# Group loads issued two groups ahead in twelve transfers instead of one group ahead in twenty-four, and extra matmuls before and between the first score products

## The chip, the cores and the metric

The program runs on the 8 cores of one Trainium2 chip. Each core computes a fixed share of the result; there is no exchange between cores. The metric is the device time, in microseconds, of the slowest core.

## The reference

```python
x = x + attn_a(layernorm(x))   # 32 query heads of width 8, 8 key/value heads, rotary embedding, causal
x = x + ffn(layernorm(x))      # 256 -> 2 x 1024 -> 256, silu(gate) * up
x = x + attn_b(layernorm(x))   # 16 heads of width 16, biases, causal
x = x + ffn(layernorm(x))
# x is (2, 1024, 256) float32
# attn_a: q, k, v = x @ wq, x @ wk, x @ wv; q, k = rope(q), rope(k)
#         softmax(causal(q @ k.T / sqrt(8))) @ v, then @ wo
```

Only the first attention (attn_a) and the little before it are touched by the change.

## The kernel before

Four cores share one batch element. Every core computes the whole first attention and the first feed-forward for its 1024 tokens, and later only its own 256 rows. The change lies in the first attention.

*Data.* Queries and keys are split into three bf16 parts each, and the parts are stored to `scratch_a` in HBM and loaded back as rows: `QT` (a ring of three buffers, one per group of four heads) and `KT` (one slot per group). 48 rows per head half hold the products of parts; three more rows (51 in all) hold the negated row maximum. There are 8 groups (`GROUPS_A`), and the 1024 tokens are two chunks of 512 (`CHUNKS`).

*Per group g.* The order of the pieces on TensorE is written out by `attention_a_plan` as `PLAN_A`, and ScalarE and VectorE follow the same list. The pieces are:
- `S(g, n)`, n = 0 to 39: scores with queries on partitions (lines 1420 and 1425, mask added by line 1400), whose row maximum VectorE takes (line 1025). Units 0 to 11 belong to chunk 0, the rest to chunk 1. The scores go round three PSUM banks (`RING`).
- `M(g, c)`: the negated maxima transposed (line 1476), copied to `mT` by ScalarE (line 746) and put into row 48 on of `QT` by `load_max` (line 530, issued by SyncE).
- `T(g, n)`: transposed scores (line 1445), exponentials on ScalarE (line 753), masks on GpSimd (line 643).
- `V(g, s)`: the weights times the values (line 1461), then `O`: the sums transposed and normalised.

The score units of group g + 1 are spread over the steps of group g, but the spread begins three steps early: `S(g + 1, 0)` comes seven units ahead of `M(g, 1)` and `T(g, 0)`. For example: `S(4, 0)`, ..., `M(3, 1)`, `T(3, 0)`, ..., `T(3, 7)`, `M(4, 0)`, `T(3, 8)`, ..., `S(5, 0)`, ..., `M(4, 1)`, `T(4, 0)`. So one period of the plan goes from `S(g, 0)` to `S(g + 1, 0)`, and holds one group's share of every kind of piece.

*SyncE's queue (SP).* SyncE issues, in this order: the stores and loads of group 0 (chunk 0, counted by `early`, then chunk 1); then for each g: `load_max(g, 0)`, `load(g + 1)` of both chunks, one piece of feed-forward weights (`load_weights(2g)`), `load_max(g, 1)`, another piece (`load_weights(2g + 1)`). `load_max(g, c)` waits until `mT` is copied, and `load_weights(n)` until GpSimd has split piece n - 1. A group's load is 24 transfers, 12 per chunk: 6 of `QT` (line 516), 6 of `KT` (line 520). `load(g)` also waits until the transposed scores of group g - 3 are done, whose `QT` buffer it takes.

*Group 0.* TensorE waits for `early` before the first score unit (line 1483), for `A_LOADED[0]` before unit 12 (line 1410), and for `load_max(0, 0)` before `T(0, 0)` (line 1436).

Of the kernel before, what the change touches and what calls it, by code (L numbers as in the profile page):

```python
# [20 lines left out]
P = 128  # L21
# [6 lines left out]
CHUNKS = TILES // CHUNK  # L28
NT = CHUNK * P
# [9 lines left out]
HG = 4  # L39
# [4 lines left out]
DA, HEADS_A, KV_A = 8, 32, 8  # L44
GROUPS_A = HEADS_A // HG
NQ_A, NQK_A, NV_A = HEADS_A * DA, (HEADS_A + KV_A) * DA, KV_A * DA
ROW_A = PARTS * DA
# [219 lines left out]
def wait(eng, sem, value):  # L267

    if value > 0:
        eng.wait_ge(sem, value)  # L270

def hybrid_layer(nc, x_in, w_qkv_a_in, w_out_a_in, w_qkv_b_in, b_qkv_b_in, w_out_b_in, b_out_b_in,
# [5 lines left out]
    with ExitStack() as ctx:  # L279
# [200 lines left out]
        @block.sync  # L480
        def _(sp):
            for c in range(CHUNKS):
                sp.dma_start(x[:, c * CHUNK:(c + 1) * CHUNK, :],
                             x_rows[:, c * CHUNK:(c + 1) * CHUNK, :]).then_inc(s_x[c], 16)
            sp.dma_start(select[:, :], select_in).then_inc(s_in.own_rows, 16)
            sp.dma_start(mask_rows[:, :], mask_rows_in).then_inc(s_in.own_masks, 16)
            sp.dma_start(mask_cols_f[:, :], mask_cols_in).then_inc(s_in.own_masks, 16)
            sp.dma_start(w_out_a[:, :, :], w_out_a_in.rearrange("(k p) n -> p k n", p=P)).then_inc(s_in.wo_a, 16)
            sp.dma_start(w_qkv_b[:, :, :], w_qkv_b_in.rearrange("(k p) n -> p k n", p=P)).then_inc(s_in.wb, 16)
            sp.dma_start(w_out_b[:, :, :], w_out_b_in.rearrange("(k p) n -> p k n", p=P)).then_inc(s_in.wb, 16)  # L490
            sp.dma_start(bias_v[:, :], b_qkv_b_in[2 * DIM:3 * DIM].partition_broadcast(P)).then_inc(s_in.bias, 16)
            sp.dma_start(bias_out[:, :], b_out_b_in.partition_broadcast(P)).then_inc(s_in.bias, 16)

            def attention_a(s, q):

                rows = scratch_a.rearrange("(b p) t -> p b t", p=P)

                def store(tiles):
                    for u in range(*tiles, 2):
                        wait(sp, q.pt_copied, u + 2)  # L500
                        sp.dma_start(rows[:, :, u * P:(u + 2) * P],
                                     parts_T[:, :, u * P:(u + 2) * P]).then_inc(q.stored, 16)
                    wait(sp, q.stored, 16 * tiles[1] // 2)

                def load(g, chunks):

                    wait(sp, s.st_ready, 2 * STEPS * (g - 2))
                    src = scratch_a[g * HG * ROW_A:(g + 1) * HG * ROW_A, :].rearrange("(a b r) t -> r b a t", a=2, b=2)
                    head = (HEADS_A + g) * ROW_A
                    for c in chunks:  # L510
                        done = aa.early if g + c == 0 else A_LOADED[g % 3]
                        t = slice(c * NT, (c + 1) * NT)
                        for b in range(2):
                            for part, n, row in Q_RUNS_A:
                                row += b * ROWS_A
                                sp.dma_start(QT[row:row + n * DA, g % 3, c, :, :],  # L516
                                             src[part * DA:(part + n) * DA, b, :, t]).then_inc(done, 16)
                            for part, n, row in K_RUNS_A:
                                row += b * ROWS_A
                                sp.dma_start(KT[row:row + n * DA, g, t],  # L520
                                             scratch_a[head + part * DA:head + (part + 1) * DA, t].unsqueeze(0)
                                             .broadcast_to([n, DA, NT])).then_inc(done, 16)

                def load_max(g, c):

                    sp.wait_ge(s.mT_copied, CHUNKS * g + c + 1)
                    n = PARTS * HG // 2 * CHUNK
                    for b in range(2):
                        row = b * ROWS_A + MAX_ROW
                        sp.dma_start(QT[row:row + PARTS, g % 3, c, :, :].rearrange("r a t -> r (a t)"),  # L530
                                     mT[b * n:(b + 1) * n, :]).then_inc(s.m_loaded, 16)

                def load_weights(n):

                    wait(sp, s_in.split_low, n)
                    col = n * NT
                    if col < 2 * KC * INTER:
                        k, col = divmod(col, 2 * INTER)
                        src = w_gate_up_in[k * P:(k + 1) * P, col:col + NT]
                        dst = w_piece[:, :]  # L540
                    else:
                        m = (col - 2 * KC * INTER) // DIM
                        src = w_down_in[m * P:(m + 2) * P, :].rearrange("(m p) n -> p m n", p=P)
                        dst = w_piece[:, :].rearrange("p (m n) -> p m n", m=2)
                    sp.dma_start(dst, src).then_inc(s_in.w_piece, 16)

                store((0, CHUNK))
                sp.wait_ge(s_in.pad, 2)
                load(0, [0])  # L550
                store((CHUNK, TILES))
                load(0, [1])
                for g in range(GROUPS_A):
                    load_max(g, 0)
                    if g < GROUPS_A - 1:
                        load(g + 1, range(CHUNKS))
                    if g < W_GROUPS:
                        load_weights(W_EACH * g)
                    load_max(g, 1)
                    if g < W_GROUPS:  # L560
                        load_weights(W_EACH * g + 1)
                    if g == 1:
                        sp.dma_start(bias_cols[:, :, :].rearrange("p s f -> p (s f)"),
                                     b_qkv_b_in[0:2 * DIM].rearrange("(f p) -> p f", p=P),
                                     allow_slow_non_contiguous=True).then_inc(s_in.bias, 16)

            attention_a(aa, qa)
            for t in range(OWN_TILES):

                wait(sp, FFN[1].x_added, t + 1)  # L570
                sp.dma_start(out_rows[:, t, :], x_own[:, t, :]).then_inc(s_out.stored, 16)
            sp.wait_ge(s_out.stored, 16 * OWN_TILES)
# [749 lines left out]
        def _(pe):  # L1322
# [55 lines left out]
            def attention_a(s, q):  # L1378
# [27 lines left out]
                def scores(g, n):  # L1406
                    i, half, heads, k0, w = UNITS[n]
                    if g == 0 and n == UNITS_OF_CHUNK[1][0]:

                        wait(pe, A_LOADED[0], 16 * LOADS_A)  # L1410
                    if g > 0 and n == 0:

                        wait(pe, A_LOADED[g % 3], 16 * LOADS_A * (CHUNKS * (g // 3 + 1) - (g % 3 == 0)))
                    bank = turn("S", g, n)
                    rows = slice(heads[0] % 2 * ROWS_A, heads[0] % 2 * ROWS_A + MAX_ROW)
                    diagonal = k0 + w == (i + 1) * P
                    before = w - P if diagonal else w
                    for x0, h in enumerate(heads):
                        if before:
                            last = nc.tensor.matmul(PS[:, bank, x0 * w:x0 * w + before],  # L1420
                                                    QT[rows, g % 3, i // CHUNK, h // 2, i % CHUNK * P:(i % CHUNK + 1) * P],
                                                    KT[rows, g, k0:k0 + before], start=True, stop=True)
                    if diagonal:
                        for x0, h in enumerate(heads):
                            nc.tensor.matmul(PS[:, bank, x0 * w + before:(x0 + 1) * w],  # L1425
                                             QT[rows, g % 3, i // CHUNK, h // 2, i % CHUNK * P:(i % CHUNK + 1) * P],
                                             KT[rows, g, k0 + before:k0 + w], start=(x0 == 0), stop=False)
                        last = add_mask(bank, heads[0] % 2, len(heads), w)
                    last.then_inc(s.s_ready, 1)
# [48 lines left out]
                                        ident_b[:, :]).then_inc(s.mT_ready, 1)  # L1478

                wait(pe, q.pt_copied, TILES - 1)
                pe.wait_ge(s_in.tables, 11)
                wait(pe, s.early, 16 * LOADS_A)
                for what, g, n in PLAN_A:
                    if what == "S":
                        scores(g, n)
                    elif what == "T":
                        scores_T(g, n // 2, n % 2)
                    elif what == "V":
                        weigh(g, n)  # L1490
# [352 lines left out]
```

## Time and profile before

| | us |
|---|---|
| median of 3 runs | 567.09 (564.38 to 570.78) |
| profiled execution, its own time | 563.13 |
| span of its slowest core (core 3) | 561.4 |
| spans of the 8 cores | 547.4 to 561.4 |
| TensorE busy | 458.3 (82%) |
| VectorE busy | 340.1 (61%) |
| ScalarE busy | 266.6 (47%) |
| GpSimd busy | 80.0 (14%) |

The rows are read from core 3 of the profiled execution. Times are from the start of its span, and 1.7 us of the execution's own time lie outside the span.

### The profile page before, as it was taken

The page shows a single profiled execution, that of the slowest core. Times are in us where ns is not written, and L with a number is a line of the kernel's source. Part 1 is how long each engine was busy: PE and PEld are TensorE (multiplying, and loading weights), DVE is VectorE, ACT ScalarE, POOL GpSimd, SP SyncE. Part 2 cuts the span into 40 slices and gives each one's busy share as a digit, 9 for nine tenths or more (in the row PEclk, how much of TensorE's full clock was granted, in tenths as well). Part 3 has the DMA queues.
Part 4 walks back from the last instruction along what each step waited for, and adds up shares of the span by engine and source line. Part 5 has one row for each costly group of instructions (what it writes and reads, how often), then busy time and mean ns, then how long its engine had stood idle before and what let it go on. Part 6 is the DMA issues. An engine that isn't in the chain of part 4 may idle for free.

```text
span 561.4 us, 9511 instructions; the slowest of 8 cores (547.4 to 561.4 us)
## 1 busy us (share of the span) xinstructions
PE 458.3 (82%) x3556; PEld 259.0 (46%) x3556; DVE 340.1 (61%) x812; ACT 266.6 (47%) x421; POOL 80.0 (14%) x123
## 2 busy tenths in 40 slices
PE   0764879699499695995969988998998998789788
PEld 0443333233143332332323322587986886455477
DVE  3675868668379395884865951546344467676333
ACT  2571323356357273572753687535054434356432
POOL 9100020022031140311401220120000000000000
PEclk9985565769799798997986999999998999699769
DMA  6133110102101011010110000000000000000000
GB/s 190 51 88 104 43 42 8 37 1 56 28 21 51 13 46 38 20 44 22 36 45 4 2 2 2 2 0 0 1 1 0 2 1 0 0 3 1 1 1 20
DMA packets 18206, 14.42 MB, mean 26 GB/s; under 512 B 4720, under 2 KB 16752, under 8 KB 18160
## 3 DMA queue, kind: packets, MB, share of 16 engines
q1 hardware_dynamic: 16848, 13.35, 8.4%
q8 instruction: 29, 0.48, 0.3%
q10 hardware_dynamic: 1312, 0.46, 0.3%
q14 instruction: 17, 0.14, 0.1%
HBM read 11.24 MB, written 2.36 MB: 24 GB/s over the span
## 4 chain that ended last, share of the span: by engine, by line
PE 47%; DVE 19%; SPq 16%; DMA 6%; issue 6%; ACT 5%; POOL 0%; ACTq 0%; DVEq 0%; POOLq 0%
PE PS L1547 15%; DVE mx L1025 11%; SPq L520 9%; PE PS L1461 8%; SPq L516 6%; PE PS L1420 4%; PE PS L1445 3%; DMA KT<-scratch_a 2%; PE PS L1400 2%; DMA w_qkv_a<-in_w_qkv_a 2%; PE PS L1620 2%; PE PS L1513 1%; DMA scratch_a<-attn_mem 1%; PE PS L1716 1%; PE PS L1696 1%
## 5 line engine op out<-in xcount | busy, mean ns | idle before, releaser
L1025 DVE TENSOR_REDUCE mx<-PS 128x1 f32<-128x512 f32 (+3 forms) x320 | 185.7, 631 | 84.5 <-PE PS L1400 72.3
L753 ACT ACTIVATE work<-PS 128x1024 f32<-128x1024 f32 (+1 forms) x192 | 147.4, 816 | 136.0 <-PE PS L1445 135.2
L1420 PE MATMUL PS<-KT,QT 48*128 48x512 bf16 (+3 forms) x320 | 93.7, 365 | 6.8 <-DMA KT<-scratch_a 3.1
L1461 PE MATMUL PS<-work,V 128*32 128x512 f32 (+3 forms) x768 | 93.8, 565 | 0.5 <-POOL work L643 0.3
L1445 PE MATMUL PS<-QT,KT 51*128 51x512 bf16 (+3 forms) x384 | 87.4, 358 | 4.7 <-ACT work L753 3.4
L643 POOL TENSOR_SCALAR_AFFINE_SELECT work<-work 128x512 f32<-128x512 f32 x64 | 40.3, 634 | 280.4 <-ACT work L753 280.4
L1425 PE MATMUL PS<-KT,QT 48*128 48x128 bf16 x256 | 46.5, 256 | 40.2 <-DMA KT<-scratch_a 39.0
L1420 PEld LDWEIGHTS PS<-KT,QT 48*128 48x128 bf16 x320 | 25.8, 98 | 87.6 <-DVE mx L1025 62.4
L1400 PE MATMUL PS<-mask_tri,mask_pick 64*128 64x128 bf16 (+1 forms) x384 | 61.4, 278 | 0.0
L1425 PEld LDWEIGHTS PS<-KT,QT 48*128 48x128 bf16 x256 | 21.9, 109 | 52.8 <-DMA KT<-scratch_a 37.2
L1547 PE MATMUL PS<-xnT_high,w_high 128*128 128x512 f32 (+1 forms) x96 | 36.0, 375 | 0.8 <-DVE xnT_low L976 0.5
L1119 DVE TENSOR_TENSOR h_sb<-gate_sb,PS 128x512 f32<-128x512 f32 (+1 forms) x24 | 14.3, 598 | 34.6 <-ACT gate_sb L784 34.6
L1547 PE MATMUL PS<-xnT_low,w_high 128*128 128x512 f32 (+1 forms) x96 | 35.1, 365 | 0.0
L1400 PEld LDWEIGHTS PS<-mask_tri,mask_pick 64*128 64x128 bf16 x384 | 32.3, 115 | 5.9 <-issue 1.4
L1547 PE MATMUL PS<-xnT_high,w_low 128*128 128x512 f32 (+1 forms) x96 | 35.0, 365 | 0.0
L784 ACT ACTIVATE gate_sb<-PS 128x512 f32<-128x512 f32 (+1 forms) x24 | 12.7, 528 | 46.7 <-PE PS L1547 46.7
L1445 PEld LDWEIGHTS PS<-QT,KT 51*128 51x128 bf16 x384 | 26.4, 99 | 17.9 <-ACT work L753 10.5
L835 ACT ACTIVATE PT_B<-PS 128x1024 f32<-128x1024 f32 (+3 forms) x32 | 22.0, 706 | 20.3 <-PE PS L1696 20.2
L1461 PEld LDWEIGHTS PS<-work,V 128*32 128x32 f32 x768 | 15.9, 113 | 20.9 <-issue 12.6
L1191 DVE CUSTOM_DVE_ANT_0 masked<-PS,mask_rows 128x512 bf16<-128x512 f32 x32 | 20.6, 688 | 7.3 <-PE PS L1666 7.3
L1547 PE MATMUL PS<-w_high,h_high 128*128 128x256 f32 x80 | 22.9, 286 | 0.0
L1547 PE MATMUL PS<-w_low,h_high 128*128 128x256 f32 x80 | 22.6, 283 | 0.0
(165 smaller groups left out, 649.5 us busy)
## 6 DMA issues: line engine op xcount, KB each, us to landing
scratch_a<-attn_mem SPq DMA_DIRECT2D x4, 512.0 KB, 3.3
w_piece<-in_w_gate_up SPq DMA_DIRECT2D x8, 256.0 KB, 2.6
QT<-scratch_a SPq DMA_DIRECT2D x32, 48.0 KB
x<-in_x SPq DMA_DIRECT2D x2, 512.0 KB, 8.2
QT<-scratch_a SPq DMA_DIRECT2D x32, 32.0 KB
w_piece<-in_w_down SPq DMA_DIRECT2D x4, 256.0 KB, 2.8
w_qkv_b<-in_w_qkv_b SPq DMA_DIRECT2D x1, 768.0 KB, 6.9
KT<-scratch_a SPq DMA_DIRECT2D x32, 24.0 KB
```

Source lines behind the costliest of these rows:

```text
L516: sp.dma_start(QT[row:row + n * DA, g % 3, c, :, :], src[part * DA:(part + n) * DA, b, :, t]).then_inc(done, 16)
L520: sp.dma_start(KT[row:row + n * DA, g, t], scratch_a[head + part * DA:head + (part + 1) * DA, t].unsqueeze(0) .broadcast_to([n, DA, NT])). ...
L643: nc.gpsimd.affine_select(out=t, in_=t, compare_op=ALU.is_ge, fill=0.0, base=0, pattern=[[0, HG], [1, P]], channel_multiplier=-1).then_inc ...
L753: nc.scalar.activation(PT[:, step % 3, 2 * half:2 * half + 2, off:NT], PS[:, 2 * half:2 * half + 2, off:NT], ACT.Exp, scale=SCALE_A).then_ ...
L835: nc.scalar.activation(dst[:, :, off:OWN], src[:, :, off:OWN], ACT.Exp, scale=SCALE_B).then_inc(s.exp_done, 1)
L1025: nc.vector.tensor_reduce(mx[:, c + half if c else 0, at:at + len(heads), i % CHUNK], PS[:, bank, 0:len(heads) * w].rearrange("p (h k) -> ...
L1400: last = nc.tensor.matmul(PS[:, bank, 0:n * w].rearrange("p (x k) -> p x k", k=w)[:, :, w - P:w], mask_pick[rows, half, :], mask_tri[rows, ...
L1420: last = nc.tensor.matmul(PS[:, bank, x0 * w:x0 * w + before], QT[rows, g % 3, i // CHUNK, h // 2, i % CHUNK * P:(i % CHUNK + 1) * P], KT[ ...
L1425: nc.tensor.matmul(PS[:, bank, x0 * w + before:(x0 + 1) * w], QT[rows, g % 3, i // CHUNK, h // 2, i % CHUNK * P:(i % CHUNK + 1) * P], KT[r ...
L1445: last = nc.tensor.matmul(PS[:, h, off:NT], KT[rows, g, j * P:(j + 1) * P], QT[rows, g % 3, c, half, off:NT], start=True, stop=True)
L1461: last = nc.tensor.matmul(PS[32 * h:32 * (h + 1), 6, off:NT], V[:, j, g, :], PT[:, step % 3, h, off:NT], start=(j == 0), stop=(j == 4 * c ...
L1547: mm = nc.tensor.matmul(dst, w[a], xs[b], start=start and a + b == 0, stop=stop and a == 1)
```

## The change

Three things are changed. First, `load` issues one transfer where it issued two: for groups 1 to 7 a transfer covers both chunks, so a group takes 12 transfers of twice the size instead of 24 (group 0 keeps its two parts of 12, and the bytes are the same). Second, `load(g + 2)` is issued after `load_max(g, 1)`, where `load(g + 1)` was issued after `load_max(g, 0)`; `load(1)` keeps its place. Third, TensorE runs matmuls whose results nobody reads (128 rows, 128 x 512, bf16, from `parts_T`, into banks 0 and 1): 12 ahead of the wait for `early`, one after each of the 12 score units of group 0, chunk 0, and 6 ahead of `T(0, 0)`.

```diff
-                def load(g, chunks):
+                def load(g, done, first, end):
                     wait(sp, s.st_ready, 2 * STEPS * (g - 2))
-                    src = scratch_a[g * HG * ROW_A:(g + 1) * HG * ROW_A, :].rearrange("(a b r) t -> r b a t", a=2, b=2)
+                    t = slice(first * NT, end * NT)
+                    src = scratch_a[g * HG * ROW_A:(g + 1) * HG * ROW_A, t].rearrange("(a b r) (c t) -> r b c a t", a=2, b=2, t=NT)
                     head = (HEADS_A + g) * ROW_A
-                    for c in chunks:
-                        done = aa.early if g + c == 0 else A_LOADED[g % 3]
-                        t = slice(c * NT, (c + 1) * NT)
-                        for b in range(2):
+                    for b in range(2):
...
-                                sp.dma_start(QT[row:row + n * DA, g % 3, c, :, :],
-                                             src[part * DA:(part + n) * DA, b, :, t]).then_inc(done, 16)
+                            sp.dma_start(QT[row:row + n * DA, g % 3, first:end, :, :],
+                                         src[part * DA:(part + n) * DA, b, :, :, :]).then_inc(done, 16)
...
-                                             .broadcast_to([n, DA, NT])).then_inc(done, 16)
+                                         .broadcast_to([n, DA, (end - first) * NT])).then_inc(done, 16)
...
                 store((0, CHUNK))
                 sp.wait_ge(s_in.pad, 2)
-                load(0, [0])
+                load(0, aa.early, 0, 1)
                 store((CHUNK, TILES))
-                load(0, [1])
+                load(0, A_LOADED[0], 1, CHUNKS)
                 for g in range(GROUPS_A):
                     load_max(g, 0)
-                    if g < GROUPS_A - 1:
-                        load(g + 1, range(CHUNKS))
+                    if g == 0:
+                        load(1, A_LOADED[1], 0, CHUNKS)
                     if g < W_GROUPS:
                         load_weights(W_EACH * g)
                     load_max(g, 1)
+                    if g + 2 < GROUPS_A:
+                        load(g + 2, A_LOADED[(g + 2) % 3], 0, CHUNKS)
                     if g < W_GROUPS:
                         load_weights(W_EACH * g + 1)
...
-                        wait(pe, A_LOADED[g % 3], 16 * LOADS_A * (CHUNKS * (g // 3 + 1) - (g % 3 == 0)))
+                        wait(pe, A_LOADED[g % 3], 16 * LOADS_A * (g // 3 + 1))
...
+                def keep_warm(n):
+                    for i in range(n):
+                        nc.tensor.matmul(PS[:, i % 2, :], parts_T[:, i % 4, 0:P], parts_T[:, 0, 0:NT], start=True, stop=True)
                 wait(pe, q.pt_copied, TILES - 1)
                 pe.wait_ge(s_in.tables, 11)
+                keep_warm(12)
                 wait(pe, s.early, 16 * LOADS_A)
                 for what, g, n in PLAN_A:
                     if what == "S":
                         scores(g, n)
+                        if g == 0 and n in UNITS_OF_CHUNK[0]:
+                            keep_warm(1)
                     elif what == "T":
+                        if (g, n) == (0, 0):
+                            keep_warm(6)
                         scores_T(g, n // 2, n % 2)
```

## Rows read from the trace of the kernel before

**Rows 1.** The page's chain of work that ended last, by line.

```profile
PE PS L1547 15%; DVE mx L1025 11%; SPq L520 9%; PE PS L1461 8%; SPq L516 6%; PE PS L1420 4%; PE PS L1445 3%; DMA KT<-scratch_a 2%; PE PS L1400 2%; DMA w_qkv_a<-in_w_qkv_a 2%; PE PS L1620 2%; PE PS L1513 1%; DMA scratch_a<-attn_mem 1%; PE PS L1716 1%; PE PS L1696 1%
```

**Rows 2.** Who waited for whom, TensorE: us in total, times, longest.

```profile
PE PS L1425 <- DMA KT<-scratch_a: 39.0, 7, 7.6
```

**Rows 3.** TensorE's timeline: start, us, instruction, in brackets idle before and its releaser.

```profile
111.71 0.39 PE L1425 MATMUL PS<-KT,QT 48*128 48x128 bf16 x2 [4.14 <-DMA KT<-scratch_a]
...
295.60 0.39 PE L1425 MATMUL PS<-KT,QT 48*128 48x128 bf16 x2 [5.87 <-DMA KT<-scratch_a]
```

**Rows 4.** SyncE's timeline, from load_max(2, 0) to the end of load(3).

```profile
133.77 1.49 SPq L530 DMA_DIRECT2D QT<-mT  x2
135.30 1.43 SPq L516 DMA_DIRECT2D QT<-scratch_a  x3
136.77 1.95 SPq L520 DMA_DIRECT2D KT<-scratch_a  x3
...
147.94 1.92 SPq L520 DMA_DIRECT2D KT<-scratch_a  x3
```

**Rows 5.** The chain in order of time: the last transfer of that load.

```profile
149.37 2.03 DMA KT<-scratch_a
```

**Rows 6.** Slices with the clock's rise: us, TensorE busy, granted clock, DMA, GB/s.

```profile
120.00:121.00 1.00, 1.00 (x8) 0.56 0.00 0
...
226.00:227.00 1.00, 1.00 (x15) 0.65 0.00 0
...
304.00:305.00 1.00, 1.00 (x8) 0.50 0.00 0
```

**Rows 7.** Stretches between waits: us, busy PE, PEld, DVE, ACT, POOL, granted clock, DMA.

```profile
77.61:107.57 29.96, 28.51 (x188) 11.63 (x187) 22.21 (x44) 11.22 (x13) 0.63 (x1) 0.56 0.08 25
111.71:143.85 32.14, 30.99 (x274) 12.36 (x274) 24.62 (x52) 18.86 (x27) 8.49 (x12) 0.86 0.11 30
...
223.53:253.36 29.83, 28.39 (x274) 11.43 (x274) 24.36 (x52) 18.78 (x27) 8.21 (x12) 0.95 0.12 33
```

**Rows 8.** A whole period, and its part at full granted clock; columns as before.

```profile
187.44:223.53 36.09, 29.17 (x274) 12.01 (x275) 25.69 (x53) 19.67 (x28) 8.63 (x12) 0.88 0.11 32
...
192.30:217.70 25.40, 24.25 (x237) 9.65 (x236) 22.78 (x46) 17.73 (x26) 7.80 (x11) 0.99 0.13 38
```

**Rows 9.** SyncE's timeline: load_max(3, 1).

```profile
201.03 1.51 SPq L530 DMA_DIRECT2D QT<-mT  x2
```

**Rows 10.** TensorE's timeline: T(3, 0) and M(4, 0).

```profile
195.23 0.39 PE L1445 MATMUL PS<-QT,KT 51*128 51x512 bf16 x1
...
204.09 0.24 PE L1476 MATMUL PS<-ident_b,neg_m 128*48 128x128 bf16 x1
```

**Rows 11.** TensorE's timeline, group 0: S(0, 0), M(0, 0) and S(0, 12) with their waits.

```profile
45.78 0.41 PE L1425 MATMUL PS<-KT,QT 48*128 48x128 bf16 x4 [3.56 <-DMA KT<-scratch_a]
...
54.14 0.30 PE L1476 MATMUL PS<-ident_b,neg_m 128*48 128x128 bf16 x1 [1.81 <-DVE neg_m L1055]
57.59 1.03 PE L1420 MATMUL PS<-KT,QT 48*128 48x512 bf16 x3 [3.15 <-DMA KT<-scratch_a]
```

**Rows 12.** VectorE's timeline: the maxima of group 0.

```profile
46.68 6.57 DVE L1025 TENSOR_REDUCE mx<-PS 128x2 f32<-128x256 f32 x12 [5.55 <-PE PS L1400]
...
58.23 13.03 DVE L1025 TENSOR_REDUCE mx<-PS 128x1 f32<-128x512 f32 x23 [4.14 <-PE PS L1420]
72.56 3.20 DVE L1025 TENSOR_REDUCE mx<-PS 128x1 f32<-128x512 f32 x5 [1.30 <-PE PS L1420]
```

**Rows 13.** Slices of 4 us around group 0: TensorE busy, granted clock, DMA, GB/s.

```profile
36.00:40.00 4.00, 1.52 (x15) 0.87 0.38 103
...
72.00:76.00 4.00, 3.02 (x29) 0.86 0.21 69
76.00:80.00 4.00, 2.62 (x21) 0.56 0.01 2
```

**Rows 14.** A slice of 5 us of the feed-forward; same columns.

```profile
365.00:370.00 5.00, 5.00 (x24) 1.00 0.00 0
```

More of the change, by code:

```diff
@@ L503, in store @@
                     wait(sp, q.stored, 16 * tiles[1] // 2)
-                def load(g, chunks):
+                def load(g, done, first, end):
                     wait(sp, s.st_ready, 2 * STEPS * (g - 2))
-                    src = scratch_a[g * HG * ROW_A:(g + 1) * HG * ROW_A, :].rearrange("(a b r) t -> r b a t", a=2, b=2)
+                    t = slice(first * NT, end * NT)
+                    src = scratch_a[g * HG * ROW_A:(g + 1) * HG * ROW_A, t].rearrange("(a b r) (c t) -> r b c a t", a=2, b=2, t=NT)
                     head = (HEADS_A + g) * ROW_A
-                    for c in chunks:
-                        done = aa.early if g + c == 0 else A_LOADED[g % 3]
-                        t = slice(c * NT, (c + 1) * NT)
-                        for b in range(2):
-                            for part, n, row in Q_RUNS_A:
-                                row += b * ROWS_A
-                                sp.dma_start(QT[row:row + n * DA, g % 3, c, :, :],
-                                             src[part * DA:(part + n) * DA, b, :, t]).then_inc(done, 16)
[L518 to L521, printed above, removed]
-                                             .broadcast_to([n, DA, NT])).then_inc(done, 16)
+                    for b in range(2):
+                        for part, n, row in Q_RUNS_A:
+                            row += b * ROWS_A
+                            sp.dma_start(QT[row:row + n * DA, g % 3, first:end, :, :],
+                                         src[part * DA:(part + n) * DA, b, :, :, :]).then_inc(done, 16)
+                        for part, n, row in K_RUNS_A:
+                            row += b * ROWS_A
+                            sp.dma_start(KT[row:row + n * DA, g, t],
+                                         scratch_a[head + part * DA:head + (part + 1) * DA, t].unsqueeze(0)
+                                         .broadcast_to([n, DA, (end - first) * NT])).then_inc(done, 16)
                 def load_max(g, c):
```

## The prediction

> **What bounds the kernel now.** I read the chain of work that ended last first, to see whether SyncE is on it. It is: issuing the loads of `KT` and `QT` (lines 520 and 516) has 9% + 6% of the span, some 84 us, while the transfers of `KT` have 2% [rows 1]. So the end waits for the issuing, one transfer after another on one queue, more than for bytes. The waits of TensorE say where: 39.0 us in seven waits for `KT` at line 1425 [rows 2]. One of them, 3.56 us, is the start of the attention [rows 11]. The other six, 35.4 us, stand ahead of `S(g, 0)` of groups 2 to 7, the first 4.14 us and the last 5.87 us [rows 3].
>
> SyncE's timeline explains one of them. `load_max(2, 0)` is issued at 133.77, the 24 transfers of group 3 from 135.30 to 149.86 [rows 4], and the last lands 2.03 us after its start, at 151.4 [rows 5], when TensorE starts `S(3, 0)`. That is 14.6 us of issuing, or 0.56 us for each transfer ((1.43 + 1.95) / 6), and 2.0 us of transfer. The load hangs on `M(2, 0)`, which stands too near ahead of `S(3, 0)`.
>
> Then the granted clock. After each such wait TensorE runs at its lower level (1.2 GHz): until 120.9 after the wait that ends at 111.7, until 226.7 after the one that ends at 223.5, beyond 305 after the one that ends at 295.6 [rows 3, 6, 7]. That is 9.2, 3.2 and about 9.5 us. The stretch of work with 9.2 us of it lasts 32.14 us, that with 3.2 us lasts 29.83 [rows 7]. The pieces are the same, so a microsecond at the lower level costs (32.14 - 29.83) / (9.2 - 3.2) = 0.38 us. It is less than the 0.5 of a TensorE that paces all, as VectorE's maxima pace a part of it.
>
> **The change part by part.**
>
> *A period without its wait.* Two ways to its length. By the clock: 29.83 - 0.38 x 3.2 = 28.6. By VectorE: in the part at full clock it is busy 22.78 of 25.40 us, 90%, and it has 25.69 us of work in a period [rows 8]; 25.69 / 0.897 = 28.6. I take 28.5. Below, it can't be under VectorE's 25.7, and if every microsecond at the lower level had cost a half, 32.14 - 4.6 = 27.5. Above, 29.8, if no clock is gained. From `S(2, 0)` at 111.71 to `S(7, 0)` at 295.60 there are five periods, 183.9 us [rows 3]; five of 28.5 are 142.5. **Gain 41.4 us.**
>
> *The ends of that stretch.* The wait ahead of `S(2, 0)` goes: **4.1 us**. After `S(7, 0)` no load follows, but its 9.5 us at the lower level go, as the wait that brought them goes: 9.5 x 0.38 = **3.6 us**.
>
> *Is each load in time?* `load(5)` now goes out behind `load_max(3, 1)`, whose two transfers are issued by 202.5 [rows 9]. `S(5, 0)` could start at 217.8, the end of the stretch, 5.77 us ahead of the 223.5 at which it starts now [rows 7]. So there are 15.2 us, and with 2.0 us for landing, 13.2 us for 12 transfers: they are in time if one takes up to 1.10 us to issue. At 0.56 each they take 6.7 us, and 6.5 us are left. At twice that, if the time of issuing followed the size, they take 13.4 us, and TensorE waits 0.2 us, or 2 us if landing doubles too. I take the near end: a transfer of `load_max` has 3 rows of 2 KB and takes 0.75 us (1.49 / 2), one of `QT` has 8 to 24 rows of 2 KB and takes 0.48 us (1.43 / 3) [rows 4], so issuing does not follow bytes. The wait for `T` of the group before costs nothing: it is met at `M(g, 1)`, which follows the last of them in the plan. For group 2 the place is behind `load_max(0, 1)`, some 28 us ahead of `S(2, 0)`.
>
> The Trainium skill, in "DMA: Bandwidth & Descriptors", section "Issuing engines are not separate DMA queues", says that the time on the sequencer to start a DMA is usually small relative to the DMA itself. Here the trace says the reverse, 14.6 us of issuing against 2.0 us of landing. Were the 16.6 us those of transfers, half as many of twice the size would win nothing, `load(5)` would land at 202.5 + 16.6 = 219.1, and 1.3 us of each wait would stay, some 8 us in all.
>
> *What is queued behind the moved load on SyncE.* `load_weights(2g + 1)` and `load_max(g + 1, 0)`. In the period read, `M(4, 0)` is at 204.1 and `T(3, 0)` at 195.2 [rows 10]; `T(4, 0)` would come at 195.2 + 28.5 = 223.7. `load_max(4, 0)` would go out at 209.2 + 0.4 and land at 213, or at 220 with twice the issuing: in time both ways, cost nothing; without this cover it would be the excess over 223.7, on every group. `load_max(g, 1)` gains, as no load stands ahead of it in its group; it waits for GpSimd's split in any case. In the period read it lands at about 203.7, 0.6 us ahead of `T(3, 8)` behind `M(4, 0)` [rows 9, 10]. That is the next thing that could be late; nothing in the change moves it, so 0, with 1 us a group as the other end. `load(1)` has 12 issues fewer, 6.7 us, and `load_max(0, 1)`, queued behind it, waits for its maxima until just ahead of 77.6 in any case [rows 7]: 0.
>
> *The matmuls that nobody reads.* A matmul of 512 columns at the lower level takes 0.43 us (512 / 1.2 GHz); by the rows 0.34 (1.03 / 3 in groups of rows that overlap) [rows 11]. The first 12 start when TensorE begins its 3.56 us of idleness, at 42.2, and last 5.1 us (4.1 to 5.1): 1.5 us past the 45.8 of now. The 12 single ones lie beside VectorE, which reduces back to back for 6.57 us [rows 12], if the clock has risen by then (2.6 us in all). I take it that it has: after waits it rose 3.2 to 9.5 us after work began. `M(0, 0)` comes some 1.5 us later, and behind it are 3.15 us of waiting for chunk 1 [rows 11], which SyncE's queue and not TensorE ends: cost 0. If the clock has not risen, they add 5.1 us and the path is about 3.5 us longer. The 6 ahead of `T(0, 0)` last 1.3 to 2.6 us. VectorE is at work for 13.03 us at that point without a gap [rows 12], and three banks hold under 2 us of scores for it, so I count **1.3 us lost**.
>
> What do they bring? In group 0 VectorE paces, so a faster TensorE brings nothing up to `M(0, 1)`. The prize is the next stretch, 77.6 to 107.6, at a granted clock of 0.56 with TensorE busy 28.5 of 30.0 us [rows 7]. The clock had risen by itself at about 73 and was lost again at about 76 [rows 13], in TensorE's wait for the maxima ahead of `M(0, 1)`, and no added matmul stands there. At 36 to 40 too it fell with TensorE busy 1.52 of 4 us [rows 13]. I take it that it is lost again: 0.
>
> *Sum.* 41.4 + 4.1 + 3.6 - 1.3 = 47.8 us. The profiled execution had 563.1, so 515.3. The median of the runs is 4.0 us above it; on that scale **519 us**. What follows the attention does not change.
>
> **The rivals.**
>
> 1. *The clock holds from group 0 on.* Then 77.6 to 107.6 is paced by VectorE: 22.21 / 0.897 = 24.8 us instead of 30.0 [rows 7, 8]: 514. With periods of 27.5 besides, 509. For it: a rise at 62 or so gives a clock that has been up for long by 75. Against it: the same wait ahead of `M(0, 1)`.
> 2. *A new wait or a longer start.* `load_max(g, 1)` late by 1 us in five groups, or periods of 29.8 (+6.5), or the start 3.5 us longer: 524 to 530. For it: only 0.6 us of slack at `T(g, 8)`.
> 3. *It doesn't do what it says: issuing grows with the size.* At 1.1 us a transfer the waits are 0 to 2 us: 519 to 529, within the above.
> 4. *Slower than before: SyncE's queue becomes the ring that all wait on.* `load(g + 2)` with its 12 issues stands between `load_max(g, 1)` and `S(g + 2, 0)`, and, through `T(g + 1, 0)`, ahead of the next `load_max(g + 1, 1)`. Round the ring: from `T(3, 0)` to the end of `load_max(3, 1)` 7.3 us (195.2 to 202.5), 12 issues, 2.0 of landing, and some 5.4 us from `S(g + 2, 0)` to `T(g + 1, 0)` (187.4 to 195.2, less half of the 4.9 us at the lower level [rows 8, 10]). That is 14.7 + 12 x for x us an issue. It passes 28.5 at x = 1.15, and the 36.1 of now at x = 1.8; at x = 2.0 a period is 38.7 us, 13 us more over five, and the time is about 572 with the first wait gone. For it: the source has one dimension more. Against it: all issues of 16 to 48 KB in the rows lie near half a microsecond.
> 5. *TensorE is not granted its full clock in a denser attention.* By the stretch at 0.56, a period would be 29.96 x 25.69 / 22.21 = 34.6 us [rows 7, 8], and the time 567.1 - (183.9 - 173.0) - 4.1 + 1.3 = 553. Against it: in the feed-forward TensorE is busy without a gap and granted 1.00 [rows 14].
>
 The trace does not agree: the dense slice on core 3 shows 1.00 with all eight cores at work.
>
> **How the numbers follow.** The forecast, with the issuing at up to 1.1 us, has 0.55 (513 to 524 by itself); the first rival 0.2; the second 0.18, the third in it; the fourth 0.03; the fifth 0.04. The range of 8 in 10 reaches from 508 (rival 1 with periods of 27.5) to 530 (periods of 29.8 and the longer start); beyond it lie the fourth and fifth and the far ends of the others. Only the fourth is slower. A measurement of this kernel can tell about 1% from no change; all cases but the fourth are past it, so faster 0.95, within 1% 0.02 (a fourth at its tipping point), slower 0.03.
>
> **What the profile after would show.** That the loads are in time: no wait of line 1425 for `KT` but those of group 0, and 12 issues in 6 to 8 us behind the later `load_max` of each group. That the periods are 28.5: the distance of the first score units of groups 3 and 4, and VectorE at about 90% in it. That the extra matmuls bring nothing beyond group 0: a granted clock near 0.5 from 78 to 107; if it is 1.0 there, rival 1. Were issues of 1 us or more to be seen, or waits for `QT<-mT` at line 1445 in each group, the prediction would be too low.

## The result, and the profile after

The changed kernel takes 521.57 us, median of 4 runs (519.71 to 522.51), beside 567.12 us for the kernel before on the same chip (564.38 to 570.78): a ratio of 0.9189, 95% interval 0.9131 to 0.9247. Where a median below and its ratio do not quite agree, some runs in which one die had a lower clock are in the median and not in the ratio. The profiled execution took 521.75 us, and its slowest core is core 7.

The chain of work that ended last, by line, on the page after. Lines 1557 and 518 are the 1547 and 520 of before.

```profile
PE PS L1557 16%; DVE mx L1025 15%; PE PS L1461 12%; PE PS L1420 7%; PE PS L1445 4%; PE PS L1400 3%; DMA w_qkv_a<-in_w_qkv_a 2%; PE PS L1469 2%; PE PS L1425 2%; PE PS L1630 2%; DMA scratch_a<-attn_mem 2%; SPq L518 1%; PE PS L1726 1%; PE PS L1706 1%; PE PS L1660 1%
```

SyncE's issuing has all but left the chain (line 518 with 1%, where lines 520 and 516 of [rows 1] had 15%), and VectorE's maxima and TensorE's products have taken its place. Who waited for whom, on TensorE, holds two waits for `KT`, both in group 0: ahead of `S(0, 0)` (line 1425) and ahead of `S(0, 12)` (columns as in [rows 2]). The six waits of groups 2 to 7 are gone.

```profile
PE PS L1425 <- DMA KT<-scratch_a: 0.8, 1, 0.8
PE PS L1420 <- DMA KT<-scratch_a: 1.1, 1, 1.1
```

SyncE's timeline, from the end of one period to the end of its load: weights, `load_max(2, 1)`, the 12 transfers of group 4, then weights and `load_max(3, 0)`.

```profile
157.79 0.35 SPq L543 DMA_DIRECT2D w_piece<-in_w_gate_up  x1
158.19 1.46 SPq L528 DMA_DIRECT2D QT<-mT  x2
159.69 2.21 SPq L514 DMA_DIRECT2D QT<-scratch_a  x3
161.95 2.53 SPq L518 DMA_DIRECT2D KT<-scratch_a  x3
164.53 2.19 SPq L514 DMA_DIRECT2D QT<-scratch_a  x3
166.76 1.95 SPq L518 DMA_DIRECT2D KT<-scratch_a  x3
168.76 0.40 SPq L543 DMA_DIRECT2D w_piece<-in_w_gate_up  x1
169.20 1.52 SPq L528 DMA_DIRECT2D QT<-mT  x2
```

A group is out in 9.0 us (8.4 in most), where [rows 4] needed 14.6. A transfer of `KT` of twice the size takes as long to issue as before (1.95 / 3 = 0.65 us); one of `QT` takes 0.74 where it took 0.45.

Three whole periods (columns as in [rows 7]):

```profile
128.47:157.27 28.80, 27.24 (x274) 11.24 (x274) 25.84 (x54) 19.45 (x29) 8.63 (x13) 1.00 0.14 41
157.27:186.07 28.80, 27.25 (x274) 11.25 (x274) 25.84 (x54) 19.45 (x29) 8.63 (x13) 1.00 0.13 41
186.07:214.87 28.80, 27.25 (x274) 11.25 (x274) 25.84 (x54) 19.45 (x29) 8.63 (x13) 1.00 0.14 41
```

28.80 us against the 36.09 of [rows 8], VectorE busy for 90% of it, and the clock at its upper level throughout.

The cores differ. Each one's span and mean granted clock:

```profile
core 0: 518.8 us, clock 0.914
core 1: 519.1 us, clock 0.918
core 2: 513.6 us, clock 0.930
core 3: 511.7 us, clock 0.937
core 4: 511.5 us, clock 0.940
core 5: 512.3 us, clock 0.937
core 6: 508.7 us, clock 0.946
core 7: 520.0 us, clock 0.915
```

To see where they part I read, on every core, the start of `M(0, 1)`, `M(1, 1)` and `M(7, 1)` (line 1476) from TensorE's timeline, and the distances between them.

| | M(0, 1) at, mean (range) | M(0, 1) to M(1, 1), cores 0 to 7 | M(1, 1) to M(7, 1) | M(7, 1) to the end |
|---|---|---|---|---|
| before | 77.3 (76.0 to 78.8) | 40.2 41.7 39.8 43.8 40.9 42.5 39.7 41.1 | 205.3 to 213.7 | 224.1 to 229.0 |
| after | 80.65 (78.0 to 81.9) | 41.5 41.5 36.5 34.0 34.0 34.0 34.0 41.5 | 172.5 to 173.1 | 224.0 to 224.2 |

Behind `M(1, 1)` all cores of the changed kernel are equal; ahead of it three of eight lose 7.5 us. That stretch on core 3, and then on core 7:

```profile
81.20:115.20 34.00, 31.13 (x255) 13.10 (x255) 27.39 (x58) 14.69 (x19) 1.95 (x3) 0.76 0.09 27
```

```profile
81.94:123.42 41.48, 40.23 (x255) 16.12 (x255) 27.87 (x58) 14.75 (x19) 2.18 (x4) 0.50 0.08 22
```

The same 255 matmuls, at a mean granted clock of 0.76 on one and 0.50 on the other. Nothing waits for a load in either. So in this execution the slowest core, which is the metric, is one of those whose clock rises last in this stretch. Behind `M(7, 1)` all eight take 224.0 to 224.2 us here; that is not so in every run, as the experiments show.

### The profile page after: what moved, and what is told of

Same layout as the page of the kernel before. It is cut to its first block, busy times and chain, and to the rows that moved or that the text cites. A ratio compares the mean times of both kernels' runs of the same rounds, so it can differ in the third digit from the quotient of the medians.

```text
span 520.0 us, 9487 instructions; the slowest of 8 cores (508.7 to 520.0 us)
## 1 busy us (share of the span) xinstructions
PE 456.0 (88%) x3586; PEld 255.1 (49%) x3586; DVE 341.3 (66%) x812; ACT 265.3 (51%) x421; POOL 80.0 (15%) x123
## 4 chain that ended last, share of the span: by engine, by line
PE 58%; DVE 23%; ACT 6%; issue 5%; DMA 4%; SPq 3%; ACTq 0%; DVEq 0%
PE PS L1557 16%; DVE mx L1025 15%; PE PS L1461 12%; PE PS L1420 7%; PE PS L1445 4%; PE PS L1400 3%; DMA w_qkv_a<-in_w_qkv_a 2%; PE PS L1469 2%; PE PS L1425 2%; PE PS L1630 2%; DMA scratch_a<-attn_mem 2%; SPq L518 1%; PE PS L1726 1%; PE PS L1706 1%; PE PS L1660 1%
## 5 line engine op out<-in xcount | busy, mean ns | idle before, releaser
L1025 DVE TENSOR_REDUCE mx<-PS 128x1 f32<-128x512 f32 (+3 forms) x320 | 185.9, 631 | 46.7 <-PE PS L1400 35.9
L1420 PE MATMUL PS<-KT,QT 48*128 48x512 bf16 (+3 forms) x320 | 91.2, 355 | 5.9 <-DVE mx L1025 3.7
L1461 PE MATMUL PS<-work,V 128*32 128x512 f32 (+3 forms) x768 | 90.3, 546 | 0.6 <-POOL work L643 0.3
L1445 PE MATMUL PS<-QT,KT 51*128 51x512 bf16 (+3 forms) x384 | 82.5, 350 | 4.7 <-ACT work L753 3.4
L1420 PEld LDWEIGHTS PS<-KT,QT 48*128 48x128 bf16 x320 | 25.3, 96 | 85.1 <-DVE mx L1025 70.0
L1400 PE MATMUL PS<-mask_tri,mask_pick 64*128 64x128 bf16 (+1 forms) x384 | 57.1, 258 | 0.0
L1425 PE MATMUL PS<-KT,QT 48*128 48x128 bf16 x256 | 43.0, 237 | 2.6 <-DVE mx L1025 1.1
L1445 PEld LDWEIGHTS PS<-QT,KT 51*128 51x128 bf16 x384 | 25.1, 97 | 19.3 <-ACT work L753 10.5
L1400 PEld LDWEIGHTS PS<-mask_tri,mask_pick 64*128 64x128 bf16 x384 | 29.3, 107 | 5.6 <-issue 1.5
L1425 PEld LDWEIGHTS PS<-KT,QT 48*128 48x128 bf16 x256 | 20.1, 101 | 15.6 <-DVE mx L1025 11.3
```

What stands on the lines that cost most here:

```text
L1025: nc.vector.tensor_reduce(mx[:, c + half if c else 0, at:at + len(heads), i % CHUNK], PS[:, bank, 0:len(heads) * w].rearrange("p (h k) -> ...
L1400: last = nc.tensor.matmul(PS[:, bank, 0:n * w].rearrange("p (x k) -> p x k", k=w)[:, :, w - P:w], mask_pick[rows, half, :], mask_tri[rows, ...
L1445: last = nc.tensor.matmul(PS[:, h, off:NT], KT[rows, g, j * P:(j + 1) * P], QT[rows, g % 3, c, half, off:NT], start=True, stop=True)
L1461: last = nc.tensor.matmul(PS[32 * h:32 * (h + 1), 6, off:NT], V[:, j, g, :], PT[:, step % 3, h, off:NT], start=(j == 0), stop=(j == 4 * c ...
```

## The experiments

Every run below was timed beside the kernel before on its own chip. The ratios are those of the runs against it, with the 95% interval.

**1. The loads alone.** The changed kernel without the extra matmuls:

```diff
-                keep_warm(12)
...
-                        if g == 0 and n in UNITS_OF_CHUNK[0]:
-                            keep_warm(1)
...
-                        if (g, n) == (0, 0):
-                            keep_warm(6)
```

> The changed kernel without the matmuls that nobody reads; the loads as in the change. Theory A (the loads are the whole gain and the matmuls only cost): M(0, 1) comes back from 78.1 to 81.9 us to the 76.0 to 78.8 of before, and the time is 3 to 4 us under the changed kernel's 521.6: about 518. Theory B (the matmuls help the clock in the first attention): the clock rises later than the 96 to 121 us of the changed kernel, and the time is 524 or more. Theory C (they cancel): 520 to 523.

Measured: 520.76 us, ratio 0.9207 (0.9154 to 0.9261). `M(0, 1)` came back to a mean of 78.0 us, as Theory A said, and the mean span of the eight cores, over the runs, is 512.3 us against 514.1 for the changed kernel (on another chip). But the slowest core is the same, since `M(0, 1)` to `M(1, 1)` again varies from 34.0 to 41.4 us with the clock. So the matmuls cost a typical core a little, and the metric nothing that can be measured: Theory C by its number, Theory A by its mechanism.

**2. The matmuls alone**, added to the kernel before.

> The kernel before with only the matmuls that nobody reads. Theory A: 3 to 4 us slower than before, 570 to 571, ratio 1.006. Theory B: the clock holds earlier and it is faster than before, 562 or less. Theory C: within 2 us of before.

Measured: 572.69 us, ratio 1.0112 (1.0075 to 1.0149): 1.1% slower. Theory A, and 2 us more than it said. Without the loads the matmuls are a loss. The profiled execution shows where more can come from. On seven cores the clock is up while the first score units run, and `M(0, 0)` comes at 56.0 to 58.3 us. On core 3, the slowest, it fell at 50.6 in the middle of them, with TensorE busy throughout (columns as in [rows 13]):

```profile
50.00:54.00 4.00, 4.00 (x20) 0.52 0.46 129
54.00:58.00 4.00, 4.00 (x17) 0.50 0.13 40
```

There the single matmuls and the scores between them run at the lower level, `M(0, 0)` comes at 64.3 and `M(0, 1)` at 87.7, where the other seven have 77.0 to 82.7.

**3. The place alone**, in 24 transfers, without extra matmuls:

```diff
...
-                        load(g + 2, A_LOADED[(g + 2) % 3], 0, CHUNKS)
+                        load(g + 2, A_LOADED[(g + 2) % 3], 0, 1)
+                        load(g + 2, A_LOADED[(g + 2) % 3], 1, CHUNKS)
...
```

> Loads two groups ahead as in the change, but in 24 transfers a group, and no extra matmuls. By the sum of the prediction there are 13.2 us for issuing, and 24 of 0.56 take 13.4: waits of 0 to 1 us a group, time within 3 us of the run with loads alone (about 520). Rival (the number of transfers is what counts): 6 us of wait a group stay, time above 550.

Measured: 522.58 us, ratio 0.9274 (0.9218 to 0.9331). On cores 1, 3, 5 and 7, and once on core 4, small waits for `KT` are left in the periods, 0.2 to 1.1 us each; this is one of them, on core 5:

```profile
202.63 0.28 PE L1427 MATMUL PS<-KT,QT 48*128 48x128 bf16 x2 [0.50 <-DMA KT<-scratch_a]
```

That is the sum of 13.4 us of issuing against 13.2 at hand, as it stood in the prediction. It holds core by core: a load takes 12.2 us to issue on cores 0, 2, 4 and 6 in most periods, and 13.5 to 14.8 on cores 1, 3, 5 and 7. The rival (above 550) falls.

**4. Half as many transfers alone**, at their old place:

```diff
-                    if g == 0:
-                        load(1, A_LOADED[1], 0, CHUNKS)
+                    if g < GROUPS_A - 1:
+                        load(g + 1, A_LOADED[(g + 1) % 3], 0, CHUNKS)
...
-                    if g + 2 < GROUPS_A:
-                        load(g + 2, A_LOADED[(g + 2) % 3], 0, CHUNKS)
```

> 12 transfers a group at their old place (one group ahead, behind load_max(g, 0)), no extra matmuls. Issuing takes 8.4 us (as the changed kernel's queue shows) instead of 14.6, so each load lands 6.2 us earlier: of waits of 4.1 to 7.6 us 0 to 1.4 stay, and the clock is not lost. Theory 1 (either part alone is enough): 518 to 523. Theory 2 (the place is needed): 2 us or more of each wait stay and the clock is still lost after them, 535 or more.

Measured: 529.79 us, ratio 0.9348 (0.9307 to 0.9389). Core 3 shows what stays:

```profile
167.23 0.28 PE L1423 MATMUL PS<-KT,QT 48*128 48x128 bf16 x2 [1.90 <-DMA KT<-scratch_a]
...
196.91 0.28 PE L1423 MATMUL PS<-KT,QT 48*128 48x128 bf16 x2 [1.25 <-DMA KT<-scratch_a]
```

There are five such waits on each core, 0.5 to 2.2 us, and `M(1, 1)` to `M(7, 1)` takes 177 to 182 us where the loads two ahead have 172.5. The first matmul behind every one of these 40 waits has the 0.28 us of the upper level, where behind the waits of 4 to 8 us of [rows 3] it has 0.39: here the short waits left the clock up. Between my two theories: the halving has four fifths of the gain by itself, and the place some 8 us more.

**5. Twice as many transfers**, at the new place. `load` of groups 1 to 7 in quarters, 48 transfers a group:

```diff
+                    for c in range(CHUNKS):
+                        for u in range(2):
+                            t = slice(c * NT + u * half, c * NT + (u + 1) * half)
...
+                                    sp.dma_start(QT[row:row + n * DA, g % 3, c, :, u * half:(u + 1) * half],
+                                                 src[part * DA:(part + n) * DA, b, :, t]).then_inc(done, 16)
```

> The loads at the place of the change in 48 transfers a group, half as large as before. By the ring of the prediction a period is 14.7 us + the issuing, 48 x 0.56 = 27: 41.7 us instead of 28.8, with a wait for KT of some 12 us in each of groups 3 to 7, and a time of about 521 + 5 x 13 = 585, slower than the kernel before. Rival (only waits outside the ring, as in the kernel before): the load has the place's whole head start, waits of 6 us or less, and the time is 555 or less.

Measured: 599.58 us in one run. Core 0, TensorE's timeline (two successive periods), and SyncE's over the load between them, first and last transfers:

```profile
192.76 0.39 PE L1446 MATMUL PS<-KT,QT 48*128 48x128 bf16 x2 [11.33 <-DMA KT<-scratch_a]
...
232.84 0.39 PE L1446 MATMUL PS<-KT,QT 48*128 48x128 bf16 x2 [10.16 <-DMA KT<-scratch_a]
```

```profile
205.95 1.46 SPq L549 DMA_DIRECT2D QT<-mT  x2
207.45 1.21 SPq L535 DMA_DIRECT2D QT<-scratch_a  x3
208.71 1.91 SPq L539 DMA_DIRECT2D KT<-scratch_a  x3
...
229.75 1.86 SPq L539 DMA_DIRECT2D KT<-scratch_a  x3
```

A period is 40.1 us on this core (40 to 41.5 over the periods), and the ring of the prediction's fourth rival gives 14.7 + 24.2 (207.4 to 231.6) = 38.9. The time, though, is set by the odd cores (1, 3, 5, 7). They issue the 48 in 26.9 to 28.4 us, where the even ones take 24.2 to 25.9. On core 7, the slowest:

```profile
203.55 0.39 PE L1446 MATMUL PS<-KT,QT 48*128 48x128 bf16 x2 [14.07 <-DMA KT<-scratch_a]
...
246.64 0.39 PE L1446 MATMUL PS<-KT,QT 48*128 48x128 bf16 x2 [12.88 <-DMA KT<-scratch_a]
```

The ring gives 14.7 + 27 = 41.7 there, and the periods are 43.1 to 45.5. So the ring is there, 1 to 4 us longer than its sum: at the new place a load that takes too long to issue sets the period, and moving loads ahead makes the kernel slower than before. Of the 14.6 us above the 585 some 8.6 are that excess: from `S(2, 0)` to `S(7, 0)` core 7 takes 217.6 us, against 5 x 41.8 = 209. The rest I put down to what I left out: `load(1)`, which also has 48 transfers and keeps TensorE waiting 5 to 9 us ahead of group 1's rows. How much of either is the clock that the waits cost was not separated.

**6. Which of the extra matmuls cost.** The changed kernel without the six ahead of `T(0, 0)`:

> The changed kernel without the 6 matmuls ahead of T(0, 0); the 12 ahead of the first scores and the 12 between them stay. M(0, 0) is 2.2 us later with all of them than with none (mean of the cores 56.9 against 54.7 us), M(0, 1) 2.65 us later (80.65 against 78.0). By the prediction's own term the first 24 cost nothing, and M(0, 1) is at 78.0 to 78.5. By the chip's M(0, 0) the first 24 cost most: M(0, 1) at 80 or more. Time within 2 us of the changed kernel's in both cases, as its slowest core is decided by when the clock rises.

and with only those six:

> The changed kernel with only the 6 matmuls ahead of T(0, 0). By the prediction's term they cost 1.3 us: M(0, 1) at a mean of 79.3. By the rival, that the first 24 cost 2.2, they cost 0.4: M(0, 1) at 78.4. Time 519 to 522.

Measured: 524.20 us, ratio 0.9199 (0.9125 to 0.9274), and 522.58 us, ratio 0.9211 (0.9162 to 0.9260). The mean of `M(0, 0)` and of `M(0, 1)` over the cores is the finer measure:

| | M(0, 0) | M(0, 1) |
|---|---|---|
| loads alone | 54.7 | 78.0 |
| with 12 + 12 | 56.2 | 77.95 |
| with the six | 54.6 | 80.65 |
| with all 30 (the change) | 56.9 | 80.65 |

Each row is one execution. A second one of the loads alone (run 7) has 54.1 and 77.2, so these means are good to about 0.8 us. The first 24 delay `M(0, 0)` by 1.5 us and `M(0, 1)` by nothing that shows: the wait for chunk 1 hides them, as long as the clock is up (run 2 has a core where it was not). The six cost about 2.65 us and are the whole cost. VectorE's timeline with only the six (slowest core):

```profile
59.16 2.48 DVE L1025 TENSOR_REDUCE mx<-PS 128x1 f32<-128x512 f32 x4 [3.08 <-PE PS L1420]
64.40 10.52 DVE L1025 TENSOR_REDUCE mx<-PS 128x2 f32<-128x256 f32 x19 [2.76 <-PE PS L1400]
```

It has had its four maxima and stands still for 2.76 us; the 13.03 us without a gap of [rows 12] are broken up.

**7. Can the clock be held?** The loads alone, with full matmuls (on `KT`'s rows of group 0) where the clock is wanted. First 8 in the wait ahead of `M(0, 1)`:

```diff
+                        if (g, n) == (0, 1):
+                            wait(pe, s.exp_done, 7)
+                            keep_warm(8)
                         transpose_max(g, n)
```

> The loads of the change, none of its extra matmuls, and 8 full matmuls (128 rows, 512 columns) in the wait ahead of M(0, 1), where all cores lose the clock at 76 to 78 us and run at the lower level until 91 to 120. Theory D (what the clock lacks is one burst at that place): it rises at about 79 and stays up, the stretch from M(0, 1) to M(1, 0) shrinks from 16.6 us to about 14, the spread of the cores in it goes, and the slowest core ends 5 to 10 us earlier: 511 to 516. Theory E (the mix of this stretch does not hold the clock, as after the change's six matmuls at 62 us, where it was lost again after 4 us): it falls again within 5 us, the stretch is as long as before or up to 1.5 us longer: 520 to 523.

Measured: 520.23 us, ratio 0.9217 (0.9140 to 0.9295). Core 6, slices of 4 us (columns as in [rows 13]):

```profile
72.00:76.00 4.00, 3.59 (x32) 1.00 0.00 0
76.00:80.00 4.00, 2.47 (x25) 0.80 0.13 36
80.00:84.00 4.00, 4.00 (x35) 0.50 0.25 68
84.00:88.00 4.00, 3.92 (x28) 0.50 0.28 80
```

Theory E by its number. Its mechanism, a mix of work that does not hold the clock, is not what the trace shows first. The clock was up through `M(0, 1)` and was lost at about 78.4, in the wait for `load_max` ahead of `T(0, 8)`:

```profile
78.63 0.61 PE L1445 MATMUL PS<-QT,KT 51*128 51x512 bf16 x2 [1.48 <-DMA QT<-mT]
```

Six of the eight cores lost it in that wait. Cores 1 and 2 kept it through the wait and lost it at about 86 and 88, with TensorE busy 0.8 to 0.9 of the time. No core has the 41 us of the loads alone: `M(0, 1)` to `M(1, 1)` takes 33.9 to 36.5. The slowest core (4) is slowest by what follows `M(7, 1)`, 230.6 us where the others have 224. Then the burst and two full matmuls ahead of each even `T` piece from step 4 on:

```diff
+                    if g == 0 and half == 0 and step > LAST_STEP[0]:
+                        keep_warm(2)
```

> As the burst at M(0, 1), and 2 full matmuls ahead of each even T piece of group 0 from step 4 on (16 more, 0.22 us each at the upper level, 0.43 at the lower). Theory D: no better than the burst alone, up to 2 us slower. Theory E: these hold the clock, so that it is at 1.0 from about 80 us to the end of the attention on every core; 40 us at the lower level on the slowest core at 0.38 give 15 us, less 3.5 for the matmuls: 508 to 513.

The stretch from `M(0, 1)` to `M(1, 1)` on core 6, then on core 7:

```profile
76.83:110.03 33.20, 29.44 (x270) 11.87 (x271) 27.24 (x58) 14.21 (x19) 1.91 (x3) 1.00 0.10 28
```

```profile
80.27:121.91 41.64, 38.47 (x271) 14.16 (x270) 27.48 (x58) 14.46 (x19) 1.91 (x3) 0.71 0.08 22
```

On seven cores the clock holds and the stretch takes 33.2 us, 0.8 under the best without them; on core 7 it fell at about 83.3 us, again in the wait for `load_max`, and that core sets the time. Its runs give no ratio: two of them took 519.2 and 521.0 us, the others 532.2 and 532.7. Two more strengths: 12 ahead of `M(0, 1)`, then 4 and 2 a step,

> The loads of the change, 12 full matmuls in the wait ahead of M(0, 1), then 4 ahead of each even T piece of steps 4 to 7 and 2 of steps 8 to 11 (36 in all). With 8 and 16 the clock held from 75 to 82 us on seven cores and fell on one, which then ended last. Theory: with more of them it holds on all eight, the spread from M(0, 1) to M(1, 1) (33.1 to 41.6 us) becomes 34 to 36 on every core, and the slowest core ends at 513 to 516. Rival: one core or more falls all the same, or the matmuls cost what the clock gives: 519 or more.

521.41 us, ratio 0.9173 (0.9135 to 0.9212): no core at 41 us, but 34.8 to 38.8 on all of them. The mean of the eight is 36.0, as with the loads alone in run 1, so on the mean the matmuls cost what the clock gives. The slowest core (0) has 36.4 there and is slowest by the 230.8 us behind `M(7, 1)`. And 8, then 3 and 2 a step, beside the loads alone on the same chip, in five rounds:

> 8 full matmuls in the wait ahead of M(0, 1), 3 ahead of each even T piece of steps 4 to 7 and 2 of steps 8 to 11 (28 in all), between the 24 that held the clock on seven cores and the 36 that cost what they gave. Theory: M(0, 1) to M(1, 1) is 33 to 35 us on all cores, where loads alone have 34.0 to 41.4, and the slowest core ends 2 to 5 us earlier than with loads alone (515 to 518). Rival: one core still falls, or nothing is gained: within 1.5 us of loads alone run beside it.

> The run with loads alone once more, beside the burst, for a comparison on one chip: 518 to 523, and M(0, 1) to M(1, 1) in steps of 34.0, 36.5 and 41.5 us, the slowest core being one with 41.5.

524.20 us, ratio 0.9204 (0.9143 to 0.9265), and 522.26 us, ratio 0.9247 (0.9212 to 0.9281). The intervals overlap. In its profile two cores lay at 40.4 and 41.4 us, and in that of the loads alone one at 41.4 (core 5). My expectation that this core would be the slowest missed: core 1 was, with 37.4 us in this stretch and 229.2 behind `M(7, 1)`. No version is shown to beat the change.

## Why the prediction came out right, and where it did not

*The waits and their cause: right.* They are gone, all six. Both parts of the change act on the same waits: the place alone has nine tenths of the gain of both, the halving alone eight (runs 3 and 4), and the two together are not the sum of the two.

*The period: right.* 28.5 forecast, 28.80 measured, from VectorE's share of 90%, which is the same in the periods after.

*The five periods, the first wait and the end of the stretch: 49.1 us forecast.* On core 3, of which the sum was made, `M(0, 1)` to `M(7, 1)` went from 43.8 + 211.2 to 34.0 + 172.5, which is 48.5 us. That is nearer than the terms were. The sum has 43.8 - 4.1 - 9.2 x 0.38 = 36.2 us for the first part, and core 3 was 2.2 faster, its clock being up from about 98 on; the second part was 2.8 slower than the 169.7 that the sum leaves for it.

*Is each load in time: right, with a size off.* Forecast 6.7 us of issuing, measured 8.4 to 9.0. I took it that issuing does not follow size. It does not for `KT`, nor for `QT` from half the size to one (run 5), but at twice the size, where the source also has one dimension more, `QT`'s went from 0.45 to 0.74 us. It stayed within the 13.2 us.

*The matmuls that nobody reads: the first 24 right at 0, the six mis-sized.* 1.3 forecast, about 2.65 measured (run 6). I had let the three banks hide half; on VectorE's timeline they hide nothing. The other case of the 24, that the clock is down, I priced at 3.5 us; on core 3 of run 2 it was some 7.4 up to `M(0, 0)`, as the scores between them are slower too.

*What the matmuls bring: the step that failed.* I put the loss of the clock down to the wait ahead of `M(0, 1)`. The slices after show another course (columns as in [rows 13]):

```profile
60.00:64.00 4.00, 3.87 (x15) 0.50 0.22 58
64.00:68.00 4.00, 3.54 (x29) 0.87 0.24 72
68.00:72.00 4.00, 3.79 (x20) 0.55 0.27 88
72.00:76.00 4.00, 4.00 (x23) 0.50 0.00 0
...
116.00:120.00 4.00, 4.00 (x36) 0.50 0.00 0
120.00:124.00 4.00, 4.00 (x33) 0.62 0.00 0
```

The clock rose at about 65.0, behind the six (so it did on all eight cores, at 60.6 to 65.0, and on none there without the six in run 6), and it was lost at about 68.4 with TensorE busy for 3.79 of 4 us, long before that wait. It then stayed at 1.2 GHz for some 55 us, in most of which TensorE had no gap. My sum had the clock up again at 104, as core 3 had it before, and so everything behind `S(2, 0)` at the upper level. On three cores it rose at 122 to 123. The six are not the cause of that: with the loads alone one core in each profile has the same 41.4 us (runs 1 and 7). Against the other cores this is 7.5 us on the core that sets the time, against my sum 5.3 (41.5 for 36.2), and my list of rivals had only the other sign of it. Run 7 shows that it is the clock and not a load: the same work and 16 matmuls more, at 1.00, take 33.2 us.

*Why the time came out near all the same.* Slowest core to slowest core, `M(0, 1)` came 4.6 us later (77.4 to 81.9), the next stretch took 2.3 less (43.8 to 41.5), the one up to `M(7, 1)` 38.6 less (211.2 to 172.6), and the rest 5.0 less (229.0 to 224.0): 41.4 us of span, against 47.8 forecast. By the terms of the sum the start is 3.3 us worse than forecast (4.6 for 1.3), the late clock 5.3, and the stretch up to `M(7, 1)` 2.9 (periods of 28.8, one of 30.2); the rest gave 5.0 back. I had the rest unchanged, as the change does not touch that work. It is the clock as well. These are the same 1423 matmuls, on core 3 before and on core 7 after (us, TensorE busy, granted clock, DMA, GB/s):

```profile
332.36:561.40 229.04, 202.86 (x1423) 0.93 0.01 2
295.97:520.00 224.03, 197.19 (x1423) 0.96 0.01 2
```

Before, the cores took 224.1 to 229.0 us for it. After, all eight took 224.0 to 224.2, but with the same loads alone single cores had 226.3, 229.1 and 229.2 again (runs 1 and 7). Nothing shows that the change brought these 5.0 us; as far as the runs show, they were luck. The scale was luck too. The profiled execution of before was 4.0 us under its median, that of after on its median, so on the medians the gain is 45.6 us and 519 is only 2.6 below the measured 521.57, where 515.3 is 6.5 below the profiled 521.75.

*The slower rival* was a sound mechanism with its point of decision in the right region: at 48 transfers its ring set the period and the kernel was slower than before. One number in it does not fit its own time: 13 us over five periods counts from 36.1, and from the mean of 36.8 before it is 9.6, which is what gives 572.

## What to carry to other kernels

When a queue's issuing is in the chain of waits, count its instructions times the issue time between the event that the first hangs on and the reader; halving the count and moving the place buy the same slack, so each alone may be nearly all, and beyond the slack a moved load becomes a ring that sets the period. Matmuls that only hold the clock are free where another wait hides them and the clock is up (24 of them here) and cost their full length where VectorE is the pace (6 of them, about 2.65 us). With eight cores and the slowest as the metric, a remedy that works on seven is worth nothing, and one that works on all eight can be hidden by a core that loses time elsewhere (230.6 and 230.8 us behind `M(7, 1)` in run 7): look at each core's stretches before judging by the median. Cores differ in their issuing too, so read the queue on the slowest one.

## What the runs showed of the hardware that I had not expected

The clock did not follow TensorE's busy time. In the stretch behind `M(0, 1)`, with score matmuls of 48 to 51 rows and 64 products of 128 rows (line 1461), TensorE was busy for 40.2 of 41.5 us at a granted 0.50; in the changed kernel the stretch came in three lengths, near 34.0, 36.5 and 41.5 us, according to when the clock rose, and in other runs of the same loads also 35.9, 37.4 and 39.9. In the period after, which has 96 such products, it held at 1.00. The changed kernel's first 12 matmuls of 128 rows began at 42.2 on core 7 and the clock was up at about 44.5. What in the instructions decides was not isolated. Even in the steady part it fell once for 3.4 us with TensorE busy, which made one period 30.2 us instead of 28.8, on seven of the eight cores the same one:

```profile
225.00:226.00 1.00, 1.00 (x9) 0.72 0.09 29
226.00:227.00 1.00, 1.00 (x8) 0.50 0.23 71
227.00:228.00 1.00, 1.00 (x13) 0.50 0.62 219
```

The cores do not issue at the same speed. The 24 transfers of a group took 12.2 to 13.1 us on cores 0, 2, 4 and 6 of the kernel before and 13.5 to 14.6 on cores 1, 3, 5 and 7. A transfer of `QT` took 0.35 us (1.06 / 3) on the even ones and 0.45 (1.35 / 3) on the odd ones, at the size of before and at half of it alike (run 5). At twice the size, where the source also has one dimension more, it took 0.73 to 0.74 on both. `KT`'s took 0.62 to 0.65 at all three sizes. Whether size or shape made the last step was not tried apart; halving the size alone changed nothing.
